# The third and fourth W1 products of a graph-convolution and LSTM kernel exchange their PSUM banks

**Trace summary.** How to read it: one execution, slowest core, us unless ns; L and a number is a source line. 1 busy time by engine, 2 the same in 40 slices (tenths; PEclk the granted TensorE clock), 3 DMA queues, 4 the chain that set the end, 5 groups by cost and what they waited for, 6 DMA issues and landing times.

```text
span 714.2 us, 11719 instructions
## 1 busy us (share of the span) xinstructions
PE 672.6 (94%) x3860; PEld 586.2 (82%) x3860; DVE 509.9 (71%) x1241; ACT 325.3 (46%) x715; POOL 80.6 (11%) x64
## 2 busy tenths in 40 slices
PE   7989999799999999999999999999999999999975
PEld 7768888688898889988998799888988988988434
DVE  6767675777478766876677767867687568687675
ACT  5326345434444444444544454453544454532925
POOL 1030021022102030113002300202010002010000
PEclk8999999899999999999999999999999999999997
DMA  8730000000000100000000100010000000002408
GB/s 311 223 75 1 1 1 1 0 1 1 1 1 0 60 1 1 1 31 31 0 0 0 59 0 0 0 59 0 1 2 1 1 1 1 1 1 86 150 0 235
DMA packets 25561, 23.95 MB, mean 34 GB/s; under 512 B 2224, under 2 KB 19504, under 8 KB 25520
## 3 DMA queue, kind: packets, MB, share of 16 engines
q1 hardware_dynamic: 23360, 22.81, 9.9%
q10 hardware_dynamic: 2160, 0.61, 0.5%
HBM read 15.03 MB, written 8.39 MB: 33 GB/s over the span
## 4 chain that ended last, share of the span: by engine, by line
issue 56%; PE 24%; DVE 10%; POOL 5%; ACT 2%; DMA 1%; SPq 0%; POOLq 0%; DVEq 0%; ACTq 0%
PE bank L909 4%; PE bank L911 3%; PE bank L910 3%; PE bank L986 3%; PE bank L971 3%; PE bank L972 3%; POOL norm L347 2%; PE bank L937 2%; POOL rstd L408 2%; DMA xa<-adj_t_dram 1%; ACT cell_tanh L482 1%; DVE rec L693 1%; PE bank L964 1%; DVE cell L682 1%; ACT gate L477 1%
## 5 line engine op out<-in xcount | busy, mean ns | idle before, releaser
L477 ACT ACTIVATE gate<-bank,bias 128x258 f32<-128x258 f32 (+1 forms) x392 | 171.6, 505 | 209.7 <-PE bank L911 209.0
L909 PE MATMUL bank<-state_hi,wih_hi 128*128 128x258 f32 (+1 forms) x392 | 122.2, 312 | 8.6 <-DVE state_lo L590 5.2
L911 PE MATMUL bank<-state_hi,wih_lo 128*128 128x258 f32 (+1 forms) x392 | 118.3, 302 | 0.0
L910 PE MATMUL bank<-state_lo,wih_hi 128*128 128x258 f32 (+1 forms) x392 | 118.0, 301 | 0.0
L971 PE MATMUL bank<-adj_hi,y_hi 128*128 128x512 f32 x256 | 102.2, 399 | 0.4 <-DVE y_hi L588 0.4
L972 PE MATMUL bank<-adj_lo,y_hi 128*128 128x512 f32 x256 | 101.5, 397 | 0.0
L693 DVE TENSOR_TENSOR rec<-gate,cell_tanh 128x258 f32<-128x258 f32 (+1 forms) x104 | 56.2, 540 | 55.7 <-ACT cell_tanh L482 55.7
L909 PEld LDWEIGHTS bank<-state_hi,wih_hi 128*128 128x128 f32 x392 | 74.4, 190 | 13.9 <-DVE state_lo L590 6.0
L482 ACT ACTIVATE cell_tanh<-cell 128x258 f32<-128x258 f32 (+1 forms) x112 | 50.6, 451 | 74.4 <-DVE cell L682 54.3
L910 PEld LDWEIGHTS bank<-state_lo,wih_hi 128*128 128x128 f32 x392 | 74.6, 190 | 2.9 <-issue 0.2
L911 PEld LDWEIGHTS bank<-state_hi,wih_lo 128*128 128x128 f32 x392 | 74.4, 190 | 0.0
(11 more groups left out here) (157 smaller groups left out, 1233.6 us busy)
## 6 DMA issues: line engine op xcount, KB each, us to landing
hidden_scratch<-hb SPq DMA_DIRECT2D x16, 256.0 KB, 2.0
hidden<-hidden_scratch SPq DMA_DIRECT2D x4, 1024.0 KB, 9.0
out_dram<-xa SPq DMA_DIRECT2D x16, 256.0 KB, 3.1
xa<-adj_t_dram SPq DMA_DIRECT2D x7, 512.0 KB, 8.9
xa<-x_dram SPq DMA_DIRECT2D x7, 512.0 KB, 7.7
xa<-x_dram SPq DMA_DIRECT2D x2, 256.0 KB, 3.8
h<-adj_t_dram SPq DMA_DIRECT2D x1, 512.0 KB, 11.4
whh_first_stage<-whh_t_dram SPq DMA_DIRECT2D x2, 256.0 KB, 11.5
```

Of the source, the lines that this page charges most:

```text
L477: act.activation(gate[:, q, st.own], gate_ps[q][:, 0:n], ACT.Tanh if q == CELL else ACT.Sigmoid, bias=bias[:, (st.p - 1) * GATES + q:(st.p ...
L909: pe.matmul(bank, a_hi, b_hi, start=first, stop=False)
L910: pe.matmul(bank, a_hi, b_lo, start=False, stop=False)
L911: return pe.matmul(bank, a_lo, b_hi, start=False, stop=last)
```

**Old kernel.**

| what | value |
| --- | --- |
| median of 3 runs | 716.42 us (716.38 to 718.1) |
| profiled execution, its own time | 716.12 us |
| its span in the profile | 714.2 us |
| granted TensorE clock, mean of the span | 0.985 |
| TensorE matmul busy | 672.6 us (94%) |
| VectorE busy | 509.9 us (71%) |
| ScalarE busy | 325.3 us (46%) |
| GpSimd busy | 80.6 us (11%) |

**Task.**

```python
# block 0: two graph convolutions, then LSTMs over windows of p = 1..4 nodes
h = relu(layernorm(x))
h = relu(adj @ (h @ Wg0 + bg0))
h = relu(adj @ (h @ Wg1 + bg1))
for p in range(1, 5):                      # torch-style gates i, f, g, o; state zero at the start
    last = lstm_last(Wih[p-1], Whh[p-1], bih[p-1], bhh[p-1], windows_of(h, p))
    h[:, p-1::p] = last                    # full windows only
x = x + h
# block 1: a normalised graph convolution, then two linear layers with batch norm
f = relu(layernorm(x))
agg = A_hat @ f                            # A_hat from adj + I and its degrees
h = relu(batchnorm(agg @ W1.T + b1))       # 128 -> 256
out = x + batchnorm(h @ W2.T + b2)         # 256 -> 128
```

**Patch.** Product 2 of W1 writes the forget gate's bank and product 3 the first small bank. The waits go with the banks: product 2 waits for ScalarE to have read the forget gate of step 9, product 3 for VectorE to have read the second linear layer out of the small bank. Step 11's forget gate then waits for ScalarE to have read piece 2 (count 3 of 4), and the transposes at the next stage's start wait for piece 3 (count 4).

```diff
         def hid_bank(n, front):
-            return (small + small if front is None else acc + [small[0], gate_ps[FORGET]])[n]
+            return (small + small if front is None else acc + [gate_ps[FORGET], small[0]])[n]
...
                     if k == P4 + 1 and q == FORGET:
-                        wait_past(pe, hid_set, g.count(4, 4 - 2 * 4))
+                        wait_past(pe, hid_set, g.count(4, 3 - 2 * 4))
...
                     if c == 0:
-                        wait_past(pe, hid_set, g.count(4, 3 - 4 * 4))
+                        wait_past(pe, hid_set, g.count(4, 4 - 4 * 4))
...
                 elif n == 2:
+                    pe.wait_ge(gate_read, g.count(NG, 2 * NG + gate_used(P4 - 1, FORGET)))
+                else:
                     pe.wait_ge(y_summed, front.count(2 * NC, NC + 1))
-                else:
-                    pe.wait_ge(gate_read, g.count(NG, 2 * NG + gate_used(P4 - 1, FORGET)))
```

**Effect.** Change in run time: -0.22%.

The changed kernel takes 714.86 us in the median of 22 runs (712.81 to 716.7), against 716.26 us for the kernel before in as many runs. The ratio is 0.9978, with a 95% interval from 0.9968 to 0.9989: about 0.2% faster, within the 0.3% that the prediction called no change, and 0.2 us from the predicted 715.1 us. The profiled execution took 714.32 us, with a span of 712.4 us (before 714.2 us) and a mean granted clock of 0.987 (before 0.985).

What follows compares the result with a forecast made beforehand. TensorE, working in order, was taken to bound the kernel where the change acts. Four stages keeping 1.0 us and the fifth 0.3 us gave 716.4 - 1.3 = 715.1 us, range 712.6 to 717.0 us.

Steps and rivals of the forecast that it cites:

- the third product would start at once: W1 products in five stages: the exchanged product fills TensorE's 0.8 us wait for the small bank; step 10 starts 0.7-0.8 us earlier.
- VectorE would not be helped: From y_lo to step 10's cell product VectorE is busy without a gap; only the tanh behind moves, about 0.25 us.
- the wait grow from 0.6 to about 1.1 us: TensorE's wait for rec_lo of step 11, in four stages: GpSimd and the cast move only 0.25 us, so it lengthens.
- the four stages would keep 1.0 us: Stages with GpSimd's multiplication beside the cast: each keeps 0.25 us of the earlier start, 1.0 us in all.
- the fifth stage: The stage without GpSimd's multiplication beside the cast: it may keep some 0.3 us more.
- The slower way out: Shifted work meets a second GpSimd operation, costing 1.6 us less 0.25 us in four stages: about 721.8 us; slower, chance 0.08.

**Why the prediction was right, and which term was mis-sized.**

The main cause: the exchange puts a W1 product that can start at once where TensorE used to wait for VectorE to read the small bank, which brings step 10 forward by 0.67 to 0.69 us in each of five stages; in four of them 0.35 to 0.46 us of it is given back some 12 us later, because TensorE then waits for a VectorE cast that stands behind a GpSimd operation, and this pair moves by only about 0.25 us (0.38 us in the first). The trace shows both: the wait for the small bank fell from 4.0 to 0.4 us, and that for the low part of step 11's state (rec_lo) rose from 2.3 to 4.0 us. With GpSimd's operation held back until that tile was written, the second wait was gone and the exchange was worth 3.6 us (713.66 to 710.05 us) in place of the 1.4 us (716.26 to 714.86 us) that it measured. Why the pair moves so little, VectorE's fixed order around step 10, is read from the traces; no run changed that order.

- That the third product would start at once and step 10 come 0.7 to 0.8 us earlier: right, nearly: 0.67 to 0.69 us in the five stages. It is the time of the product that fills the gap, three matmuls that start 0.23 us apart, and so a little less than the wait.
- That VectorE would not be helped, because it is busy from the split of the second linear layer to step 10's cell product, and that only the tanh behind it could move, by 0.25 us: right. In the stage whose timelines were laid side by side the cell product starts 6.22 us after the first W1 product in both kernels, the tanh 0.22 us earlier.
- That GpSimd's chain, which starts from VectorE's moments after step 10, and the cast behind it would move by 0.25 us, and the wait grow from 0.6 to about 1.1 us: right. GpSimd's multiplication starts 14.63 us after the first W1 product, before 14.86; the cast still takes 1.87 us; the wait is 1.0 us a time, at most 1.1 us.
- That the four stages would keep 1.0 us: right in size. From the first W1 product of the first of the five stages to that of the fifth, the two traces differ by 307.70 - 306.65 = 1.05 us: 0.34 us in the first, where VectorE had some room (its cell product came 6.13 us behind the first W1 product, before 6.27 us), then 0.24, 0.23 and 0.24 us.
- That the fifth stage, which has no such multiplication, might keep 0.3 us more: this term was too small. It kept 0.70 us (the changed kernel's lead grew from 1.27 us at that stage's first W1 product to 1.97 us at GpSimd's power at 635.24 us, before at 637.21 us), the whole gain of the exchange; the waits of TensorE behind it are the same in both traces but for 0.2 us. The sum by the rows is thus 1.05 + 0.70 = 1.75 us, where the prediction had 1.3 us and the median shows 1.4 us. So it is in part luck that the median fell within 0.2 us of the forecast: the interval of the ratio allows a gain of 0.8 to 2.3 us.
- The slower way out, a meeting with a second GpSimd operation, did not happen. GpSimd's first operation, the subtraction of the mean, does hold up VectorE's candidate product longer than before (1.22 us against 0.79), but only because that product now starts earlier behind the same operation: it ends 0.28 us after that operation in both kernels. VectorE's work of step 11 thus hangs on GpSimd twice.

The earlier release of the forget gate's bank, the other thing that the edit does, has no share: with the stricter wait put back the span was 712.5 us (712.4 us without it) and the waits were the same.

The Trainium skill, SBUF — State Buffer, section "Who interferes with whom", says that VectorE and GpSimd share a pair of SBUF ports, that a cast in a two-port mode contends for it, and that the one that issues first holds it for the whole instruction while the other blocks. The traces agree: with GpSimd's multiplication 0.26 us ahead the cast takes 1.87 us, and with the multiplication held behind it 0.30 us. In which mode the cast ran no run shows.

**What to carry to other kernels.**

When an engine that works in order waits for a buffer, look whether the next piece of work has a free one: here the exchange of two buffers cost no busy time (672.6 us in both kernels). Before counting the wait as gain, follow the engine to its next wait and ask whether what ends that one moves too; here it hung on VectorE and GpSimd, and half to two thirds of the gain of four stages was lost there. The second wait was the dearer one: a semaphore wait that put GpSimd's large operation behind VectorE's short one on the critical path took 4.8 us off the changed kernel, over three times what the exchange itself had brought, and 2.6 us off the kernel before.

**What the runs showed of the hardware that was not expected.**

A wait of TensorE costs more than the idle time shown beside it. In the kernel before, the recurrent part of step 12 shows 0.60 us idle, counted from the modelled end of the matmul in front. From the first input product of step 12 to the second recurrent gate's it took 333.57 - 330.89 = 2.68 us, and with no wait, in the kernel before with GpSimd's multiplication held back until rec_lo was written, 332.78 - 330.96 = 1.82 us: the wait cost 0.86 us. In the changed kernel the same stretch took 332.77 - 329.68 = 3.09 us, so that 1.02 us of shown idle cost 1.27 us. Matmuls overlap (they start 0.12 us apart and show 0.28 us each), and the first after a wait is longer, 0.39 us. The ends of these stretches, first in the kernel before, then in the kernel before with GpSimd held back, and the last one of the changed kernel:

```profile
330.89 0.28 PE L909 MATMUL bank<-state_hi,wih_hi 128*128 128x258 f32 x1
...
333.57 0.28 PE L909 MATMUL bank<-rec_hi,whh_hi 128*128 128x258 f32 x1
```

```profile
330.96 0.28 PE L911 MATMUL bank<-state_hi,wih_hi 128*128 128x258 f32 x1
...
332.78 0.28 PE L911 MATMUL bank<-rec_hi,whh_hi 128*128 128x258 f32 x1
```

```profile
332.77 0.28 PE L909 MATMUL bank<-rec_hi,whh_hi 128*128 128x258 f32 x1
```

Four such waits make 4 x 1.27 = 5.1 us. From the first W1 product of the first of the five stages to that of the fifth, holding GpSimd back took the trace of the changed kernel from 306.65 to 301.47 us, 5.2 us less, though its waits for rec_lo add up to only 4.0 us. The median fell by 4.8 us. In the profiled execution of the changed kernel with GpSimd held back about 1.0 us is lost again in the fifth stage (60.46 us to the next first W1 product, in place of 59.48 us), where the granted TensorE clock, a mean of its two levels of 1.2 and 2.4 GHz, was 0.97 from 545 to 606 us and 1.00 in the changed kernel as it is; TensorE had worked with hardly a gap before that, 306.2 of the 307 us from 238 to 545 us (in the changed kernel as it is 302.4 us). How far the other executions show the same is open.

Not every GpSimd operation holds VectorE up. While GpSimd's power on 128 x 8 elements (L408) shows 1.82 us, from 327.76 to 329.58, VectorE's products and sums of two SBUF tiles take their normal 0.42 and 0.43 us (L679, L682). The two operations on 128 x 1024 elements hold such a product (L677, 1.22 us) and the cast (1.87 us). GpSimd's spans in a profile are rough, so when the power really touches SBUF is not shown. The Trainium skill, SBUF — State Buffer, section "Who interferes with whom", says that a VectorE instruction with two SBUF inputs contends with a GpSimd instruction that reads SBUF; for this power on a small tile the trace shows no such delay.
